# Layer 1's loads: place and block in one number, two offset loads a step, all transfers of a step in one turn

**Trace summary.** How to read it: one execution, slowest core, us unless ns; L and a number is a source line. 1 busy time by engine, 2 the same in 40 slices (tenths; PEclk the granted TensorE clock), 3 DMA queues, 4 the chain that set the end, 5 groups by cost and what they waited for, 6 DMA issues and landing times.

```text
span 3572.1 us, 69285 instructions
## 1 busy us (share of the span) xinstructions
PE 2766.7 (77%) x11356; PEld 1631.3 (46%) x11356; DVE 2316.0 (65%) x4992; ACT 2042.4 (57%) x6516; POOL 2241.2 (63%) x1670
## 2 busy tenths in 40 slices
PE   2678888888888888978888788877877878878342
PEld 1444444444444446844444444444444444444142
DVE  5078888888888885336666666666666666666334
ACT  2544444444444442247777777777777777877222
POOL 0067777777777771017777777777777777777500
PEclk9999999999999996569999999999999999999755
DMA  4544444444444442039999999999999999999954
GB/s 103 175 111 112 111 110 111 111 111 112 110 111 112 112 109 22 10 80 178 178 179 176 184 180 182 180 180 179 179 180 181 181 182 178 185 180 180 164 127 98
DMA packets 470977, 504.09 MB, mean 141 GB/s; under 512 B 122196, under 2 KB 451297, under 8 KB 470809
## 3 DMA queue, kind: packets, MB, share of 16 engines
q0 software_dynamic: 159744, 272.74, 46.0%
q1 hardware_dynamic: 278444, 176.24, 20.8%
q10 hardware_dynamic: 32746, 54.66, 5.0%
HBM read 257.16 MB, written 271.82 MB: 148 GB/s over the span
## 4 chain that ended last, share of the span: by engine, by line
SPq 37%; issue 12%; PE 5%; DMA 5%; DVE 2%; ACT 1%; POOL 1%; ACTq 0%; DVEq 0%; POOLq 0%
SPq L503 8%; SPq L514 8%; SPq L517 7%; SPq L504 4%; SPq L515 4%; SPq L518 4%; DMA acc<-sums 3%; PE pq L624 2%; PE pw L624 2%; DMA sums<-acc,where 1%; SPq L369 1%; PE pq L656 0%; DMA one<-table 0%; DMA one<-ids 0%; DVE acc L1357 0%
## 5 line engine op out<-in xcount | busy, mean ns | idle before, releaser
L611 POOL DMA_INDIRECT sums<-acc,where x832 | 1323.2, 1590 | 677.0 <-issue 419.7
L600 POOL DMA_INDIRECT one<-table,one x832 | 917.3, 1102 | 441.4 <-issue 192.8
L913 ACT ACTIVATE two<-st,sh_r 128x160 f32<-128x160 f32 x2496 | 866.8, 428 | 26.4
L624 PE MATMUL pq<-acc,one 128*128 128x481 f32 x1664 | 874.5, 609 | 5.8 <-ACT acc L925 5.3
L624 PE MATMUL pq<-two,one 128*125 128x449 f32 x1664 | 689.1, 557 | 3.7 <-DVE two L1204 3.7
L624 PE MATMUL pq<-one 125*128 125x160 f32 (+1 forms) x1666 | 321.3, 343 | 336.1 <-DVE one L1260 175.3
L624 PE MATMUL pw<-fc,hT 64*128 64x192 f32 (+1 forms) x3328 | 438.8, 384 | 155.1 <-DVE two L1204 154.3
L624 PEld LDWEIGHTS pq<-one 125*128 125x128 f32 (+1 forms) x1666 | 266.6, 213 | 494.0 <-DMA one<-table 468.2
L624 PEld LDWEIGHTS pw<-fc,hT 64*128 64x128 f32 x3328 | 295.1, 201 | 377.2 <-DVE two L1204 189.1
L624 PEld LDWEIGHTS pq<-two,one 128*125 128x125 f32 x1664 | 297.6, 189 | 291.9 <-issue 285.1
L1216 DVE COPY acc<-pq 128x481 f32<-128x481 f32 x208 | 137.0, 659 | 422.4 <-PE pq L624 327.4
(11 more groups left out here) (191 smaller groups left out, 3311.4 us busy)
## 6 DMA issues: line engine op xcount, KB each, us to landing
one<-ids SPq DMA_DIRECT2D x416, 128.0 KB
one<-table SPq DMA_DIRECT2D x416, 80.0 KB
one<-ordered SPq DMA_DIRECT2D x416, 64.0 KB
ordered<-in_edge_attr ACTq DMA_DIRECT2D x200, 125.0 KB
sums<-sT ACTq DMA_DIRECT2D x200, 117.2 KB
acc<-sums SPq DMA_DIRECT2D x20, 1050.0 KB
one<-table,one POOLq DMA_INDIRECT x832
sums<-acc,where POOLq DMA_INDIRECT x832
```

The source lines that it names most:

```text
L600: pool.indirect_dma_start(gath[:, u % SL, t * F:(t + 1) * F], None, table0, bass.IndirectOffsetOnAxis(ap=i_ap, axis=0)).then_inc(gathered[ ...
L611: pool.indirect_dma_start(sums[t], bass.IndirectOffsetOnAxis(ap=where[:, u % DEEP, t:t + 1], axis=0), agg[:, u % DEEP, t, 0:MW], None, com ...
L624: return nc.tensor.matmul(o, l, r, start=start, stop=stop)
L913: last = nc.scalar.activation(gsh[:, u2 % 2, t, m * F:(m + 1) * F], xs[:, u2 % 2, t, :], ACT.Copy, scale=sh_r[:, bass.ds(s2 * (T * 3) + (t ...
```

**Starting point.**

| what | value |
|---|---|
| profiled execution, its own time | 3573.8 us |
| its span | 3572.1 us |
| PE busy over the span | 2766.7 us (77%) |
| DVE busy | 2316.0 us (65%) |
| ACT busy | 2042.4 us (57%) |
| POOL busy | 2241.2 us (63%) |
| mean rate of the DMA over the span | 141 GB/s |
| chain that ended last: SP's queue | 37% of the span |

**Reference program.**

```python
x = _layernorm(x + _L0_gnn_ref(x, node_vec1, edge_attr_16, edge_attr_4, src, dst, ...), axis=-1)
x = _layernorm(x + _L1_gnn_ref(x, edge_attr_3, edge_attr_64, ..., edge_index), axis=-1)
# inside layer 1
s, v = s @ W_nl0, jnp.einsum('nmi,mk->nki', v, W_nl1)
w = jax.nn.relu(edge_feature @ W_fc1) @ W_fc2
xs, xv = s[dst], v[dst]
...                                   # products of w, xs, xv and the edge's direction: tp, 480 numbers an edge
agg = jax.ops.segment_sum(tp, src, num_segments=N) / DENOM
```

**Modification.** The first edge of a piece (up to 100000) and its block (0 to 24) are stored as one number, 32 times the edge plus the block. SP loads it once for each piece and forms the three offsets in registers, by shift, mask, multiply and an added base. All six transfers of step s are begun in turn s: the two of the features behind the wait for `ef_turned`, then the other four behind the waits for `matched` and `expanded`. Layer 0's row loads take their offset from the same number with a shift. The node table's tensor in DRAM has 32 blocks in place of 25; the last 7 are not used.

```diff
-        table1 = nc.dram_tensor("table1", (NB * TSTRIDE,), F32).ap()
+        table1 = nc.dram_tensor("table1", (32 * TSTRIDE,), F32).ap()
...
+            def place(s, h):
+                return sp.value_load(place_i[0:1, bass.ds(s * PARTS + h, 1)], min_val=0, max_val=32 * E + 31)
...
-                    first = sp.value_load(start_i[0:1, bass.ds(s * PARTS + h, 1)], min_val=0, max_val=E)
+                    first = place(s, h) >> 5
...
             def edge_loads(s, u, turn):
-                if is_step(s):
-                    if not before(s, DEEP):
-                        sp.wait_ge(ef_turned, s - (DEEP - 1))
-                    sp.sem_inc(passed[0], 1)
-                    for h in range(PARTS):
-                        first = sp.value_load(start64_i[0:1, bass.ds(s * PARTS + h, 1)], min_val=0, max_val=2 * E + STEP)
-                        sp.dma_start(ef[:, u % DEEP, h, :],
-                                     flat64[bass.ds(first * EF, n1)].rearrange("(p w) -> p w", p=128)).then_inc(ef_in[u % DEEP], 16)
-                s2, u2, turn2 = back(s, u, turn, 2)
-                if is_step(s2):
-                    d = u2 % DEEP
-                    if not before(s2, DEEP):
-                        sp.wait_ge(matched, s2 - (DEEP - 1))
-                        sp.wait_ge(expanded, s2 - (DEEP - 1))
-                    sp.sem_inc(passed[0], 1)
-                    for h in range(PARTS):
-                        first = sp.value_load(start_i[0:1, bass.ds(s2 * PARTS + h, 1)], min_val=0, max_val=E)
-                        sp.dma_start(idb[:, d, h, :],
-                                     flat_ids[bass.ds(first * 2, PIECE * 2)].unsqueeze(0).to_broadcast([128, PIECE * 2])).then_inc(ids_in[d], 16)
-                        off = sp.value_load(accoff_i[0:1, bass.ds(s2 * PARTS + h, 1)], min_val=0, max_val=(NB - 1) * MW)
-                        sp.dma_start(xblk[:, d, h, :],
-                                     table1[bass.ds(off * (TSTRIDE // MW), TB)].rearrange("(p w) -> p w", p=128)).then_inc(xblk_in[d], 16)
+                d = u % DEEP
+                if not before(s, DEEP):
+                    sp.wait_ge(ef_turned, s - (DEEP - 1))
+                sp.sem_inc(passed[0], 1)
+                at_ = [place(s, h) for h in range(PARTS)]
+                for h in range(PARTS):
+                    sp.dma_start(ef[:, d, h, :],
+                                 flat64[bass.ds((at_[h] >> 5) * EF + base64, n1)].rearrange("(p w) -> p w", p=128)).then_inc(ef_in[d], 16)
+                if not before(s, DEEP):
+                    sp.wait_ge(matched, s - (DEEP - 1))
+                    sp.wait_ge(expanded, s - (DEEP - 1))
+                for h in range(PARTS):
+                    sp.dma_start(idb[:, d, h, :],
+                                 flat_ids[bass.ds((at_[h] >> 5) * 2, PIECE * 2)].unsqueeze(0).to_broadcast([128, PIECE * 2])).then_inc(ids_in[d], 16)
+                    sp.dma_start(xblk[:, d, h, :],
+                                 table1[bass.ds((at_[h] & 31) * TSTRIDE, TB)].rearrange("(p w) -> p w", p=128)).then_inc(xblk_in[d], 16)
...
-            turns(edge_loads, sp, UL, NSTEP, 2)
+            base64 = sp.value_load(base64_i[0:1, 0:1], min_val=0, max_val=(E + STEP) * EF)
+            turns(edge_loads, sp, UL, NSTEP, 0)
...
-            ts(sorted_f[:, :], flag_i[:, :], 0.5, float(E + STEP), ALU.is_lt, ALU.mult)
-            link(cp(start_i[:, :], start_f))
-            ts(start64_i[:, :], start_f, sorted_f[:, 0:1], None, ALU.add)
+            ts(base64_i[:, :], flag_i[:, :], 0.5, float((E + STEP) * EF), ALU.is_lt, ALU.mult)
+            stt(place_i[:, :], start_f, 32.0, banks[0:1, 1, 0, 0:NPIECE], ALU.mult, ALU.add)
```

More of the change, by code:

```diff
@@ L132, in gnn_kernel @@
         blk125 = sb("blk125", [128, NPIECE])
-        start_i = sb("start_i", [1, NPIECE], I32)
-        start64_i = sb("start64_i", [1, NPIECE], I32)
-        sorted_f = sb("sorted_f", [1, 1])
+        place_i = sb("place_i", [1, NPIECE], I32)
+        base64_i = sb("base64_i", [1, 1], I32)
         accoff_i = sb("accoff_i", [1, NPIECE], I32)
@@ L391, in block_of @@
                 return table0.rearrange("(b p) f -> p b f", p=BN)[:, bass.ds(g * GB, GB), :]
-            t = table1.rearrange("(b w) -> b w", w=TSTRIDE)[:, 0:BN * F].rearrange("b (p f) -> p b f", p=BN)
+            t = table1.rearrange("(b w) -> b w", w=TSTRIDE)[0:NB, 0:BN * F].rearrange("b (p f) -> p b f", p=BN)
             return t[:, bass.ds(g * GB, GB), :]
@@ L1014, in _ @@
                 act.dma_start(sums[t][N:N + DUMP, :], zero[:, 0:MW]).then_inc(s_cleared, 16)
-            act.dma_start(table1.rearrange("(b w) -> b w", w=TSTRIDE)[:, BN * F:TB], zero[0:NB, 0:TB - BN * F]).then_inc(s_cleared, 16)
+            act.dma_start(table1.rearrange("(b w) -> b w", w=TSTRIDE)[0:NB, BN * F:TB], zero[0:NB, 0:TB - BN * F]).then_inc(s_cleared, 16)
             turns(first_layer, act, UN, NSTEP, 3)
```

**Predicted.** SP's queue was taken to bound layer 1 at 8.53 us a step; with nearly full DMA engines a step falls to about 8.2 us, 208 x 0.3 = 62 us less, giving 3510 us, range 3370 to 3575 us.

**Outcome.** Run time went down by 2.4%.

The changed kernel takes 3483.8 us (median of 4 runs, 3482.1 to 3485.7) against 3569.0 us: a ratio of 0.976, 95% interval 0.974 to 0.978, or 85 us less. The forecast was 3510 us, in a range from 3370 to 3575 us.

What follows compares the result with a forecast made beforehand.

Steps and rivals of the forecast that it cites:

- That SyncE bounds the kernel: Layer 1: the SP queue sets the pace at 8.53 us a step, waiting only 0.6 us in 1000.
- its new need: SP's own work in layer 1 after the change: about 6 us a step, so it stops being the bound.
- Four loads fewer: SP in layer 1: four of six loads removed, up to 0.84 us each, or 3.4 us a step.
- new register instructions: SP in layer 1: some fifteen added, estimated at 0.05 us each, 0.8 us a step.
- The likeliest case: Layer 1: DMA engines nearly full, packets overlapping a little; step about 8.2 us, 62 us less, 3510 us.
- a floor of 7.3 us: GpSimd's sends in layer 1 as next bound: 7.26 us a step, 264 us less, 3308 us.
- no gain at all: Layer 1: if the DMA share of 1.01 means full engines, nothing is gained; 0.17 chance of within 0.2%.
- the DMA engines are nearly full: Layer 1: DMA share 1.01 at 181 GB/s, same bytes after the change, so only a little overlap remains.
- 92 sends: GpSimd in layer 1: sends read from the waits as held for an earlier one to land; sign of full DMA.
- the buffers stay three deep and each transfer's wait the same, so the shorter lead of the features costs little: Layer 1's feature transfers: beginning them later costs little; no size given.
- The rival, that six transfers in a burst delay the sends,: Layer 1: sends land later, 0.15 us a step more, 3603 us; chance of slower 0.10.

**Why the prediction was right, and where it was not.**

**The main cause.** Before the change SyncE's own instruction stream set the pace of layer 1: six offset loads from SBUF and six transfers a step took all of its 8.53 us, with 0.6 us of waiting in 1000; the loads alone took 2.84 us of a step. With the packed number alone (four loads a step), and the features still begun two steps ahead, the kernel took 3465.3 us, 112 us less than the kernel before timed beside it (3577.0 us). With the one turn alone and six loads it took 3823.5 us, some 250 us more than before; SyncE's loop was shortened from six steps to three for that, by estimate 17 us of the 250. So the saved loads brought the gain and the one turn cost part of it. Both together (two loads a step) gave 3483.8 us, 85 us less.

**That SyncE bounds the kernel was right**, and so was its new need, though its terms were right only together. The forecast was about 6 us a step, and it now works 5.4 us and waits 2.8 us. Four loads fewer were put at 3.4 us, but gave 2.84 - 0.86 = 1.98 us: the 0.84 us a load had been read from the whole time between two issues, register instructions included. And 0.8 us were added for new register instructions, while in the trace these fell from 18.8 to 12.5 a step. The two errors go opposite ways.

**The likeliest case was right in its size, in part by luck.** It put the step at about 8.2 us, a choice between a floor of 7.3 us and no gain at all; it is 8.13 us, 85 us less in all where 62 us had been forecast (from 8.53 to 8.2 us it is 0.33 us and 69 us; the sum took 0.3). But the ground given for it, that the DMA engines are nearly full by their share of 1.01 and overlap a little, isn't borne out. The share stood at 1.01 at 181 GB/s, at 1.01 at 189 GB/s in the changed kernel and at 1.00 at 193 GB/s with the packed number alone, so it told nothing of what was left. The Trainium skill's page "Perfetto Trace Analysis" (section "Identifying the Most-Contended Engine") advises against occupancy as the measure for the DMA, since sixteen engines make it misleading; this trace agrees, by those three rates at one share. Nor had 92 sends waited for an earlier one to land, as the forecast read from the view of waits: send by send, a landing held up 13, by 4.8 us of 1000.

**What holds the new pace is mostly GpSimd's own work.** The forecast had named it as the next floor and put it too low, at 7.26 us: it counted 105.5 us between the 469 sends, but some 0.305 us lie between any two, so that even before the change four sends took 4 x (1.589 + 0.305) = 7.58 us. In the changed kernel they take 7.65 of the 8.13 us. The rest is waiting for the numbers to send (28.2 us of 1000) and for an earlier send to land (23.2 us). Both waits come with the sends' traffic: with the sends' bytes halved the changed kernel took 3368.6 us, 115 us less, at 7.53 us a step, with GpSimd issuing all the time and both waits gone.

**The step that holds only in part: "the buffers stay three deep and each transfer's wait the same, so the shorter lead of the features costs little".** The cost was small here, but not for that reason. Each wait is the same, but SyncE takes them in order. In the changed kernel the next step's features stand behind SyncE's wait for VectorE's compare of node numbers, which frees a buffer that the features don't use, and TensorE's weight loads alone waited 194 us of 1000 for them. The loop from one such compare over SyncE's remaining issues and the features' landing to the compare two steps on took 15.15 us in the stretch looked at, 7.58 us a step, close to the pace of 8.13 us. Without the one turn that wait is gone, and the time was 0.6% lower (3465.3 us), in spite of two loads more; the two kernels were not timed beside each other, and their intervals only just part. With six loads in the loop it costs some 250 us. What made the one turn cheap in this change is the packed number beside it.

**The rival, that six transfers in a burst delay the sends,** is seen in its effect, but not from that cause. From a send's start to the last of its landing the median was 6.1 us before and 6.6 us in the changed kernel, and GpSimd's waits for a landing grew from 4.8 to 23.2 us of 1000. With the packed number alone, where the features keep their old lead, it was 6.5 us and 21.5 us. So later landings go with the faster pace; what a burst adds to them isn't shown.

**What the forecast did not see is why the loads were dear.** A load took 0.26 us at least, but 0.35 to 0.43 us in the median and 0.47 us on the mean under the kernel's traffic. With half the sends' bytes the medians in the kernel before were 0.27 us, and the six loads together took 1.83 us in place of 2.84 us. SyncE's pace in that kernel fell by just this 1.01 us to 7.52 us a step, the same as GpSimd's, and the change was then worth 12 us (3381.0 to 3368.6 us), no more than the measurements' uncertainty. The gain comes from six loads that are slowed by the sends' traffic, not from six loads as such. By which way the traffic slows a load no run shows.

**What to carry to other kernels.**

When the queue that issues transfers never waits, count its register loads, and look at their spread as well as at their shortest: in traffic they grow, and packing two offsets in one number takes out a whole load for a shift and a mask. Don't let a transfer that could start early queue behind a wait that it doesn't need; taking turns in order turns separate waits into one loop. A DMA share of 1 says that packets are always under way, not that no more would go through: look for the engine that never idles. And before a wait in a table of waits is believed, compare it with the idle time that the engine shows when nothing holds it up (0.30 us between two sends here): a wait no longer than that is none.

**What was not expected of the hardware.**

- SP's loads from SBUF to a register: 0.26 us at the shortest in every run, in the kernel before 0.35 to 0.43 us in the median and up to 1.02 us; with half the sends' bytes 0.27 us and up to 0.60 us. The means are 0.47 and 0.31 us. The median misses part of it: with the one turn and six loads in a short loop, with whole sends at 158 GB/s, it was 0.28 us, but the mean 0.43 us.
- A packet of the sends' queue took less time the faster the kernel ran. Its share times 16 engines times 1000 us over its packets gives 0.699 x 16000 / 59094 = 189 ns with the one turn and six loads in a short loop (158 GB/s), 0.744 x 16000 / 67512 = 176 ns before, 0.730 x 16000 / 70832 = 165 ns after, and 0.707 x 16000 / 72209 = 157 ns with the packed number alone (193 GB/s). So the time of a packet is not a fixed cost to be multiplied by a count. Why it falls was not tried.
- With six loads, one turn and a loop of six steps, SP stood 5.8 to 9.3 us at each jump back of its loop in layer 1, and the instruction queue moved 191 packets in place of 31; with a loop of three steps there were 28 packets and no stand. The Trainium skill's page "Runtime: NRT & Kernel Launch" (section "Instruction fetch mechanics") says that a jump to a target outside the instructions held at the time must first fetch it; the packets agree. Why the kernel before, with as many loads and transfers in its six-step loop, shows no such stand stays open.
- TensorE's granted clock was higher where TensorE was busier. Over 2000 to 3000 us it was 0.93 of its higher level (2.4 GHz) before, with 808 us busy; 0.97 after, with 825 us; 1.00 with the packed number alone, with 840 us; 0.87 with the one turn and six loads in a short loop, with 769 us.
